# Last attention round without look-ahead, last-stage loads moved to SyncE, zeros written in two parts

## The edit

In the first stage the eight loads for the third are no longer issued by ScalarE but by SyncE, behind its stores of the records, with `w1T` last; their semaphore lives on and is awaited by SyncE at the end of the second stage. ScalarE zeroes the first three gather buffers without waiting for its last store, the other three after it. In the second stage the last round is written out behind the loop, and its steps leave out each load, transpose, score and exponential that belongs to an item behind the last.

```diff
 # project_and_list, SyncE, behind the loop over the records
+            sp.wait_ge(kv_done, NG * 2 * TG)
+            for dst, src in early:
+                sp.dma_start(dst, src).then_inc(early_in, 16)
...
 # project_and_list, ScalarE
             for g in range(NG):
                 group(g)
-            for dst, src in early:
-                act.dma_start(dst, src).then_inc(early_in, 16)
+            act.wait_ge(counted, 1)
+            act.wait_ge(zeros_set, 1)
+            act.wait_ge(late_out, 16 * 3)
             for b in range(2):
                 act.wait_ge(q_out[b], stored(b))
-                act.wait_ge(kv_out[b], stored(b))
-            act.wait_ge(late_out, 16 * 3)
-            act.wait_ge(counted, 1)
-            act.wait_ge(zeros_set, 1)
-            for buffer in zero:
+            act.wait_ge(kv_out[0], stored(0))
+            for n, buffer in enumerate(zero):
+                if n == len(zero) // 2:
+                    act.wait_ge(kv_out[1], stored(1))
                 act.activation(buffer, zeros[...], ACT.Copy).then_inc(zero_set, 1)
             act.wait_ge(zero_set, len(zero))
-            act.wait_ge(early_in, 16 * len(early))
...
 # attend
-        def each_step(engine, step, count):
+        def each_step(engine, step, last):
             for b in range(NB):
                 step(Item(0, b))
-            with engine.Fori(1, count) as k:
+            with engine.Fori(1, last) as k:
                 for b in range(NB):
                     step(Item(k, b))
+            for b in range(NB):
+                step(Item(last, b), NB - 1 - b)
+
+        def follows(n, rest):
+            return rest is None or n <= rest
...
 # attend, TensorE (the other engines alike)
-            def step(it):
-                keysT(it.ahead(3), 0)
+            def step(it, rest=None):
+                if follows(3, rest):
+                    keysT(it.ahead(3), 0)
                 probT(it, 0)
                 probT(it, 1)
-                keysT(it.ahead(3), 1)
-                scores(it.ahead(2))
+                if follows(3, rest):
+                    keysT(it.ahead(3), 1)
+                if follows(2, rest):
+                    scores(it.ahead(2))
                 values(it)
...
 # attend, SyncE, at the end
             sp.wait_ge(spread_in, 16 * len(spread))
+            for semaphore, value in landed:
+                sp.wait_ge(semaphore, value)
...
 # layer
+        largest = early.pop()
         early += [(vec[:, n, :], a[name]...broadcast_to([P, D]))
-                  for n, name in enumerate(("bo", "g1", "be1", "b2", "g2", "be2"))]
+                  for n, name in enumerate(("bo", "g1", "be1", "b2", "g2", "be2"))] + [largest]
```

More of the change, by code:

```diff
@@ L77, in wait_alone, with project_and_list @@
         engine.sem_inc(passed, 1)
-def project_and_list(nc, a, q_tab, kv_tab, cell_tab, rec_tab, it_tile, it_reset, it_last, rounds, early, zero):
+def project_and_list(nc, a, q_tab, kv_tab, cell_tab, rec_tab, it_tile, it_reset, it_last, rounds, early, early_in, zero):
     with ExitStack() as ctx:
@@ L160, in project_and_list @@
         b_in, c_in = sem("b_in"), sem("c_in")
-        early_in, zero_set = sem("early_in"), sem("zero_set")
+        zero_set = sem("zero_set")
         x_in = [sem(f"x_in_{b}") for b in range(2)]
@@ L549, in _ @@
             link(dve.tensor_copy(rounds[:, 0:1], need[:, 0:1]))
-            link(dve.tensor_scalar(rounds[:, 1:2], need[:, 0:1], -1.0, None, op0=ALU.add))
+            link(dve.tensor_scalar(rounds[:, 1:2], need[:, 0:1], -3.0, None, op0=ALU.add))
             link(dve.tensor_scalar(need[:, 1:2], need[:, 0:1], float(NB), float(NB), op0=ALU.mult, op1=ALU.add))
@@ L647, in _, with attend @@
                 decode(k)
-def attend(nc, kv, spread, q_tab, kv_tab, rec_tab, it_tile, it_reset, rounds, ctx_out, ident_in, which_in):
+def attend(nc, kv, spread, landed, q_tab, kv_tab, rec_tab, it_tile, it_reset, rounds, ctx_out, ident_in, which_in):
     with ExitStack() as ctx:
@@ L736, in _ @@
         def _(sp):
-            count = sp.value_load(rounds[0:1, 0:1], min_val=2, max_val=ROUNDS)
+            count = sp.value_load(rounds[0:1, 0:1], min_val=3, max_val=ROUNDS)
+            last = sp.value_load(rounds[0:1, 1:2], min_val=0, max_val=ROUNDS - 3) + 2
             def load_rec(it):
@@ L757, in store @@
                     .then_inc(ctx_stored[it.b % R3], 16)
-            def step(it):
-                load_q(it.ahead(Q_AHEAD))
+            def step(it, rest=None):
+                if follows(Q_AHEAD, rest):
+                    load_q(it.ahead(Q_AHEAD))
                 if it.reused(1):
                     store(Item(it.k - 1 if it.b == 0 else it.k, NB - 1 if it.b == 0 else it.b - 1))
-                load_rec(it.ahead(REC_AHEAD))
+                if rest is None:
+                    load_rec(it.ahead(REC_AHEAD))
                 if isinstance(it.i, int) and it.i < len(spread):
@@ L776, in _ @@
                 load_rec(Item(0, b))
-            each_step(sp, step, count)
-            last = sp.value_load(rounds[0:1, 1:2], min_val=1, max_val=ROUNDS - 1)
+            each_step(sp, step, last)
             store(Item(last, NB - 1))
@@ L782, in _ @@
             sp.wait_ge(spread_in, 16 * len(spread))
+            for semaphore, value in landed:
+                sp.wait_ge(semaphore, value)
             for b in range(NB):
-                wait_alone(sp, passed, (rec_in[b], count * 16 + 16 * len(range(b, REC_AHEAD, NB))))
+                wait_alone(sp, passed, (rec_in[b], last * 16 + 16 * len(range(b, REC_AHEAD, NB))))
             for b in range(R3):
-                wait_alone(sp, passed, (q_in[b], count * (NB // R3 * 16) + (16 * len(range(b, Q_AHEAD, R3)))))
+                wait_alone(sp, passed, (q_in[b], count * (NB // R3 * 16)))
         @block.gpsimd
         def _(pool):
-            count = pool.value_load(rounds[0:1, 0:1], min_val=2, max_val=ROUNDS)
+            count = pool.value_load(rounds[0:1, 0:1], min_val=3, max_val=ROUNDS)
+            last = pool.value_load(rounds[0:1, 1:2], min_val=0, max_val=ROUNDS - 3) + 2
             def gather(out, src, index, **bounds):
@@ L811, in take_words, with step @@
                 pool.tensor_copy(words[it.b % R3][:, :, :], kv[it.b][:, :, bass.ds(KVW + tile, WORDS)].bitcast(I32)).then_inc(words_done, 1)
-            def step(it):
-                load_kv(it.ahead(KV_AHEAD))
-                take_words(it.ahead(WORDS_AHEAD))
+            def step(it, rest=None):
+                if follows(KV_AHEAD, rest):
+                    load_kv(it.ahead(KV_AHEAD))
+                if follows(WORDS_AHEAD, rest):
+                    take_words(it.ahead(WORDS_AHEAD))
             assert WORDS_AHEAD == KV_AHEAD - 1
@@ L822, in _ @@
             take_words(Item(0, WORDS_AHEAD - 1))
-            each_step(pool, step, count)
+            each_step(pool, step, last)
             for b in range(NB):
-                wait_alone(pool, passed, (kv_in[b], count * (16 * CK) + 16 * CK * len(range(b, KV_AHEAD, NB))))
+                wait_alone(pool, passed, (kv_in[b], count * (16 * CK)))
         @block.tensor
@@ L830, in _ @@
             pe.wait_ge(init, 3)
-            count = pe.value_load(rounds[0:1, 0:1], min_val=2, max_val=ROUNDS)
+            last = pe.value_load(rounds[0:1, 1:2], min_val=0, max_val=ROUNDS - 3) + 2
             def keysT(it, u):
@@ L904, in _ @@
                     scores(Item(0, b))
-            each_step(pe, step, count)
+            each_step(pe, step, last)
         @block.scalar
@@ L909, in _ @@
             act.wait_ge(const_in, 32)
-            count = act.value_load(rounds[0:1, 0:1], min_val=2, max_val=ROUNDS)
+            last = act.value_load(rounds[0:1, 1:2], min_val=0, max_val=ROUNDS - 3) + 2
             def keysT(it, u):
@@ L937, in probT, with step @@
                 act.activation(pT[:, j, :, :].rearrange("p c q -> p (c q)"), pT_ps[:, j, :], ACT.Copy).then_inc(pT_read, 1)
-            def step(it):
-                keysT(it.ahead(3), 0)
+            def step(it, rest=None):
+                if follows(3, rest):
+                    keysT(it.ahead(3), 0)
                 probT(it, 0)
                 probT(it, 1)
-                keysT(it.ahead(3), 1)
-                probs(it.ahead(1))
+                if follows(3, rest):
+                    keysT(it.ahead(3), 1)
+                if follows(1, rest):
+                    probs(it.ahead(1))
             for b in range(3):
@@ L949, in _ @@
             probs(Item(0, 0))
-            each_step(act, step, count)
+            each_step(act, step, last)
         @block.vector
@@ L958, in _ @@
             dve.tensor_scalar(ident_b[:, :], ident[:, :], MASKED, None, op0=ALU.mult).then_inc(init, 1)
-            count = dve.value_load(rounds[0:1, 0:1], min_val=2, max_val=ROUNDS)
+            last = dve.value_load(rounds[0:1, 1:2], min_val=0, max_val=ROUNDS - 3) + 2
             STAT, MASK, FADE = 3, CK, 1
@@ L1014, in merge, with step @@
```

(23 more changed lines are left out.)

## The program it belongs to

```python
mask = adj.astype(jnp.float32) + jnp.eye(n)
q, k, v = (heads(h @ W.T + b) for W, b in ((Wq, bq), (Wk, bk), (Wv, bv)))
scores = jnp.einsum('nhd,mhd->hnm', q, k) / sqrt(D_K)
scores = jnp.where(mask[None] == 0, -1e9, scores)
ctx = jnp.einsum('hnm,mhd->nhd', softmax(scores), v).reshape(n, D_MODEL)
h1 = layer_norm(h + ctx @ Wo.T + bo, ln1_g, ln1_b)
ff = relu(h1 @ W1.T + b1) @ W2.T + b2
return layer_norm(h1 + ff, ln2_g, ln2_b)
```

## Baseline

| | us |
|---|---|
| median of 3 runs | 2017.46 (2012.57 to 2018.83) |
| profiled execution | 2013.55, its span 2011.9 |
| TensorE busy | 1892.1 (94% of the span) |
| VectorE busy | 1299.7 (65%) |
| ScalarE busy | 958.2 (48%) |
| GpSimd busy | 473.6 (24%) |
| first stage ends, second begins | about 350 |
| second stage ends, third begins | about 1134 |

### One profiled run, no edit

One profiled execution on the slowest core, in us unless ns is written; L12 is line 12 of the kernel. 1 busy time (PEld: TensorE's weight loads), 2 busy tenths in 40 slices (PEclk: granted clock), 3 DMA queues, 4 the chain that ended last, 5 costly groups with the idle time before them and its releaser, 6 DMA issues. The chain is left out here.

```text
span 2011.9 us, 53814 instructions
## 1 busy us (share of the span) xinstructions
PE 1892.1 (94%) x17562; PEld 1576.3 (78%) x17562; DVE 1299.7 (65%) x3153; ACT 958.2 (48%) x2209; POOL 473.6 (24%) x590
## 2 busy tenths in 40 slices
PE   5999994689999999999999689999999999999997
PEld 4777773467777777777777478888888888888886
DVE  6997857367777777777777745455555555555443
ACT  3222223367777777778878642332333322323221
POOL 0244340344444444444444200000000000000000
PEclk9899997699999999999999889999999999999999
DMA  9999948798887898877776200100000000010100
GB/s 369 390 381 385 356 158 289 272 302 267 280 272 238 249 290 266 260 239 239 237 212 203 62 22 33 32 32 31 31 31 31 30 27 27 30 31 21 31 11 21
DMA packets 173394, 336.57 MB, mean 167 GB/s; under 512 B 52755, under 2 KB 110115, under 8 KB 164640
## 3 DMA queue, kind: packets, MB, share of 16 engines
q0 software_dynamic: 51792, 151.54, 23.7%
q1 hardware_dynamic: 103952, 148.45, 21.4%
q10 hardware_dynamic: 17600, 35.96, 5.0%
HBM read 327.67 MB, written 60.10 MB: 193 GB/s over the span
## 5 line engine op out<-in xcount | busy, mean ns | idle before, releaser
L793 POOL DMA_INDIRECT kv<-kv_tab,att_rec x334 | 339.2, 1015 | 313.6 <-PE att_o_ps L888 145.1
L1208 PE MATMUL ff_hid_ps<-ff_hT,ff_high 128*128 128x256 f32 x2048 | 371.5, 283 | 1.7 <-DVE ff_hT L1358 1.7
L1284 ACT ACTIVATE it_tile<-ff_hid_ps,ff_b 128x256 f32<-128x256 f32 x256 | 107.5, 471 | 477.0 <-PE ff_hid_ps L1208 477.0
L1208 PEld LDWEIGHTS ff_hid_ps<-ff_hT,ff_high 128*128 128x128 f32 x2048 | 321.2, 189 | 9.5 <-DVE ff_hT L1358 2.1
L1224 PE MATMUL ff_w_ps<-ff_high,ff_hid 128*128 128x512 f32 x1024 | 323.1, 396 | 0.0
L916 ACT ACTIVATE att_kT<-att_tr_ps 128x512 f32<-128x512 f32 x330 | 200.4, 607 | 189.1 <-PE att_tr_ps L841 189.1
L1208 PE MATMUL ff_hid_ps<-ff_hT,rest_w1T 128*128 128x256 f32 x1024 | 288.5, 282 | 0.0
L1406 DVE TENSOR_TENSOR ff_hid<-it_tile,ff_hid 128x512 fp32r<-128x512 f32 x128 | 88.6, 692 | 286.8 <-ACT ff_hid L1287 281.5
L841 PE MATMUL att_tr_ps<-att_ident,kv 128*128 128x128 f32 x1320 | 217.6, 288 | 50.6 <-DMA kv<-kv_tab,att_rec 47.2
L929 ACT ACTIVATE att_s<-att_s_ps,att_negm 128x256 f32<-128x256 f32 x652 | 259.5, 509 | 0.0
L993 DVE TENSOR_REDUCE att_gmax<-att_s_ps 128x4 f32<-128x1024 f32 x164 | 200.7, 1224 | 69.6 <-ACT att_s L929 43.2
(11 more groups left out here) (207 smaller groups left out, 2583.3 us busy)
## 6 DMA issues: line engine op xcount, KB each, us to landing
qkv_adj<-in_adj_tab SPq DMA_DIRECT2D x64, 1024.0 KB, 10.5
att_qT<-q_tab SPq DMA_DIRECT2D x165, 128.0 KB
ctx_items<-att_orun SPq DMA_DIRECT2D x162, 130.0 KB
kv_tab<-qkv_kv ACTq DMA_DIRECT2D x6, 2056.0 KB, 27.2
qkv_x<-in_xT ACTq DMA_DIRECT2D x8, 1024.0 KB, 15.2
it_reset<-in_x SPq DMA_DIRECT2D x16, 512.0 KB, 3.4
ff_cx<-ctx_items SPq DMA_DIRECT2D x62, 130.0 KB, 2.7
out_rows<-ff_h SPq DMA_DIRECT2D x15, 512.0 KB, 2.8
```

The lines of the kernel that those rows point to most:

```text
L793: return pool.indirect_dma_start(out=out, out_offset=None, in_=src, in_offset=bass.IndirectOffsetOnAxis(ap=index.bitcast(U32), axis=0), ** ...
L1208: mm = pe.matmul(hid_ps[:, n % 2, j * RF:(j + 1) * RF], part(1, k)[:, i, f * P:(f + 1) * P], hT[l][:, i, :], start=(i, l, k) == todo[0], s ...
L1284: ins = act.activation(raw[n % 2][:, cols], hid_ps[:, n % 2, cols], ACT.Relu, bias=b1[:, f:f + 1])
```

## Measured

New time over old: 1.003, so close to no change.

The changed kernel takes 2021.47 us, the kernel before 2016.70 us on the same chip (medians of 11 executions each): the ratio on record is 1.003, 95% interval 1.0019 to 1.0041. It is slower by about 0.3%: 4.8 us by the medians, 6.0 by the ratio. The profiled execution took 2019.10 us, its span is 2017.4 us.

What follows compares the result with a forecast made beforehand. TensorE is busy for 94% of the span, so the change can act only at the two handovers: 2017.5 + 8.5 - 5.5 = about 2020 us. Predicted 2019 us, 8 times in 10 between 2009 and 2026.

Steps and rivals of the forecast that it cites:

- Loss at the first handover: Start of the second stage: first gather at about 363.5 us in place of 354.88, a loss of about 8.5 us.
- the time of the bytes: First handover: 6.8 MB from about 344 us at 369 to 390 GB/s take 17.5 to 18.5 us.
- if the queue is served in order: SyncE's queue at the first handover: first records land only after the loads' bytes, at about 363 us.
- its way to 2010 us: First handover: small record loads pass the bulk, nothing is lost; 2 us and 5.5 us gained, ending at 2010 us.
- Gain at the first handover: First handover: zeros without ScalarE's issuing in front end before the records; the block may begin some 2 us sooner.
- Gain at the last round: End of attention: TensorE sheds unread transposes and scores, and statistics before the last sum go; about 5.5 us gained.
- The sum: Whole kernel: 2017.5 + 8.5 - 5.5 = about 2020 us, with 2019 us predicted.
- within 0.3%: Whole kernel: time within 0.3% of the kernel before, chance 0.5.
- slower: Whole kernel: slower than the kernel before, beyond the within-0.3% case, chance 0.23.

## Looking back

### Why the prediction was right, and where it was not

The kernel became slower by 0.3% (2021.47 against 2016.70 us) because 6.8 MB of weights and vectors for the third stage were moved from a stretch in which VectorE was still making the records to the very moment at which the second stage asks for its first records and keys. Issued behind the store of the records, they kept the DMA engines full from 345 to 365 us while the compute engines had next to nothing to do, and the first gather started at 365.8 instead of 354.9 us. With the 4 MiB of `w1T` issued by ScalarE at the end of the projections again, and all else as changed, the first gather starts at 354.4 and the kernel is faster than the one before (2007.81 against 2012.94 us, 0.9973); with 4 MiB more in the same place it takes 2030.46 us (1.0087).

- **Loss at the first handover: right in place and kind, a fifth too small.** The prediction put the first gather at 363.5, 8.5 us late; it came 10.9 late. The step that was off is the time of the bytes, 17.5 to 18.5 us from 344: 6.8 MB were divided by 369 to 390 GB/s, the best slices of the page before. The last load landed at 364.7, after 20.7 us. The rate was lower, 313 GB/s for the first ten microseconds with the engines full and 428 and 384 after that, on average 360; and there were more bytes, 7.2 MB between 345 and 365 by these rates, for the end of the records' store and the second stage's own loads fall into that stretch too. In time, the loads with the zeros, and the last round as before, cost 0.55% (2024.53 against 2014.66 us: 9.9 us by the medians, 11 by the ratio, 7 to 15 by its interval), about as much as the gather is late.
- **The condition "if the queue is served in order": too narrow.** The prediction took the loss to hang on records queueing behind the bulk on SyncE's own queue, and its way to 2010 us on their passing it. With the same eight loads at the same moment on ScalarE's queue, the first gather came 6.2 us sooner and the first transposes only 2.7 us, and the kernel still lost (2018.66 against 2014.66 us, 1.0024). Passing the bulk helps little when records and gathers must share the same engines with it. The Trainium skill, "DMA: Bandwidth & Descriptors", section "Issuing engines are not separate DMA queues", says that transfers started by ScalarE, SyncE or GpSimd run on the same 16 engines and interleave; this trace agrees, with 10.2 us for a request for records that takes 2.6 us when the engines are free.
- **Gain at the first handover: small, as said.** The second stage's first request stands at 350.3 instead of 352.3 us, 0.65 of which the first stage had gained before. The zeros, done 10.6 us sooner, were on no path afterwards: SyncE's last issue of a load ends at 348.5, ten microseconds behind them, and with the loads on ScalarE as before the zeros end at 347.7 and the second stage begins at the same time.
- **Gain at the last round: right.** 5.5 us were predicted, 5.8 measured (16.62 instead of 22.42 us over the last five items), and half a microsecond of it is lost again between the last sum and the third stage. Alone it makes the kernel faster by 0.23% (2010.93 against 2014.66 us: 3.7 us by the medians, 4.6 by the ratio).
- **The sum: right in sign and within the range, low by 2 to 3 us.** 8.5 - 5.5 put the change 3 us behind, at 2020, and 2019 was named as likeliest; measured are 4.8 us by the medians and 6.0 by the ratio, because the loss was sized too small. The ratio, 1.0030, lies on the line between the forecast's "within 0.3%" and "slower". The two halves add up: 0.55% less 0.23% is 0.32%. The excess at the start and the gain nearly cancel, so the time hides that one half of the change was worth keeping.

### What to carry to other kernels

Take a transfer off a stage's end only after asking which transfers come next: the old wait cost some two microseconds at most, because the bytes moved while the records were made, and the new place cost 11. Not every byte is dear there: from the store of the records to the first gather it took 11.2 us with no loads behind the store, 12.1 with 2.6 MB, 22.8 with 6.8 MB and 33.0 with 11.0 MB; the largest load alone, 4 MiB, made nearly all of the loss. Bulk that nobody needs soon belongs into a stretch where the DMA engines have room, or (not tried here) behind the first loads of the next stage; another queue does not replace that. And when a change has two halves, time each: here one gave 0.23% and the other took 0.55%.

### What the runs showed of the hardware that was not expected

A small load on an otherwise empty queue is not quick while another queue is full: from the request for the records to the gather that waits for them it took 10.2 us beside bulk on another engine's queue, 15.5 us behind the bulk on its own, 2.6 us with free engines.

TensorE's granted clock rose at very different times after the first handover, and not by the change alone. In the kernel before, TensorE starts again at 362.92 after 38 us of idling and has 1.2 GHz (0.50) until 385 (two windows: stretch, length, busy time and count of PE, PEld, DVE, ACT and POOL, granted clock, DMA share, GB/s):

```profile
380.00:385.00 5.00, 5.00 (x28) 4.06 (x30) 0.98 (x5) 4.41 (x12) 0.00 (x0) 0.50 0.76 255
385.00:390.00 5.00, 5.00 (x80) 3.82 (x72) 3.45 (x10) 3.10 (x9) 2.00 (x2) 0.98 0.18 32
```

In the changed kernel it starts at 373.30 after 49 us of idling, and the stretch from 380 to 385 already has a mean of 0.90. In the profiled executions the changed kernel so made up a part of its late start: its first item was summed 5.7 us late (393.63 against 387.90) though its first transposes were 10.4 us late. The kernel with the last round alone starts at 363.64, as the one before, has 2.4 GHz (1.00) from 372 on, and sums its first item at 383.97, 3.9 us sooner than the one before. That is why the medians of many executions, not one pair of traces, carry the size of the loss.

The loop scatters likewise: from item 18 to item 155 it took 624.54 us in the kernel before and 630.13 in the changed one, 5.6 us more, which looked like a second loss; with the last round alone it took 625.18, with the loads alone 627.82, with the loads back on ScalarE 628.82. Neither part of the change alone brings the 5.6 us back. The traces show where the time goes: TensorE waits for gathered keys before it transposes them (waits from 476 to 1100 us, total us, times, longest; the kernel before, then the changed one):

```profile
PE att_tr_ps L841 <- DMA kv<-kv_tab,att_rec: 5.7, 17, 1.0
PE att_tr_ps L858 <- DMA kv<-kv_tab,att_rec: 10.6, 23, 1.8
```

With the last round alone these waits are 6.2 us, with the loads alone 8.1, with the loads back on ScalarE 9.0, in the same order as the loop's times. Why the gathers land later in some executions stays open, and with one trace of each kernel it is not shown whether the change has a part in it.
